# A layer-norm moved between engines and between steps of a pipelined transformer layer

**Profile.** How to read it: one execution, slowest core, us unless ns; L and a number is a source line. 1 busy time by engine, 2 the same in 40 slices (tenths; PEclk the granted TensorE clock), 3 DMA queues, 4 the chain that set the end, 5 groups by cost and what they waited for, 6 DMA issues and landing times.

```text
span 1512.2 us, 28386 instructions
## 1 busy us (share of the span) xinstructions
PE 1307.5 (86%) x9810; PEld 637.4 (42%) x9810; DVE 914.3 (60%) x1717; ACT 815.4 (54%) x1108; POOL 501.5 (33%) x776
## 2 busy tenths in 40 slices
PE   3356668899999989999999989999989989999998
PEld 1122233344443545344443535444443535444554
DVE  6644565665766675666766576666756576663351
ACT  2235455665747565665746565665746565566331
POOL 4244251523424151523424151523424151524110
PEclk9665769999999999999999999999999999999999
DMA  3110301203030302203030402203030401111200
GB/s 107 57 59 16 115 15 68 57 30 116 16 124 15 130 15 86 54 30 116 15 124 15 130 15 80 60 30 115 16 124 15 125 21 69 55 45 50 72 15 14
DMA packets 69267, 91.87 MB, mean 61 GB/s; under 512 B 11180, under 2 KB 40460, under 8 KB 69132
## 3 DMA queue, kind: packets, MB, share of 16 engines
q1 hardware_dynamic: 69132, 90.04, 18.4%
HBM read 36.97 MB, written 25.69 MB: 41 GB/s over the span
## 4 chain that ended last, share of the span: by engine, by line
PE 50%; DVE 16%; issue 12%; ACT 9%; DMA 7%; SPq 4%; POOL 1%; DVEq 0%; ACTq 0%; POOLq 0%
PE psC L1085 14%; PE psV L1033 10%; DMA x_in<-in_L_attn_x 6%; PE psA L940 5%; PE psC L1069 5%; PE psA L958 4%; DVE rm_off L749 4%; PE psC L1098 3%; PE psV L1049 3%; DVE rm_diag L756 3%; DVE rm_off L746 2%; ACT probs L503 2%; ACT y L484 2%; PE psB L1015 2%; SPq L310 1%
## 5 line engine op out<-in xcount | busy, mean ns | idle before, releaser
L503 ACT ACTIVATE probs<-psB,exp_scale 128x1024 f32<-128x1024 f32 x320 | 355.4, 1111 | 185.1 <-PE psB L1015 183.7
L1085 PE MATMUL psC<-h1h,w 128*128 128x512 f16 x1024 | 390.5, 381 | 7.4 <-issue 7.4
L1085 PE MATMUL psC<-h1l,w 128*128 128x512 f16 x1024 | 388.1, 379 | 0.0
L424 POOL TENSOR_SCALAR_AFFINE_SELECT probs<-probs 128x256 f32<-128x256 f32 (+1 forms) x448 | 196.5, 452 | 380.1 <-ACT probs L503 380.0
L432 POOL TENSOR_SCALAR_AFFINE_SELECT diag<-diag 128x1024 f32<-128x1024 f32 x128 | 140.6, 1099 | 509.5 <-ACT diag L511 508.0
L511 ACT ACTIVATE diag<-psA 128x1024 f32<-128x1024 f32 x128 | 131.1, 1024 | 204.6 <-PE psA L958 204.0
L746 DVE TENSOR_REDUCE rm_off<-psA 128x2 f32<-128x768 f32 x128 | 122.4, 956 | 148.5 <-PE psA L958 148.4
L958 PE MATMUL psA<-kS,qS 64*128 64x128 f16 (+2 forms) x1792 | 134.6, 255 | 78.9 <-DVE rm_off L747 37.0
L803 DVE SCALAR_TENSOR_TENSOR h2l<-psC,h2h 128x512 f16<-128x512 f32 x128 | 87.9, 687 | 184.3 <-ACT h2h L536 184.3
L1085 PEld LDWEIGHTS psC<-h1h,w 128*128 128x128 f16 x1024 | 99.7, 97 | 149.2 <-issue 61.5
L1033 PE MATMUL psV<-probs,vv 128*32 128x512 f32 (+3 forms) x2048 | 160.8, 457 | 1.6 <-POOL probs L424 1.2
(11 more groups left out here) (135 smaller groups left out, 1745.8 us busy)
## 6 DMA issues: line engine op xcount, KB each, us to landing
outs<-osum SPq DMA_DIRECT2D x64, 256.0 KB, 2.1
x_in<-in_L_attn_x SPq DMA_DIRECT2D x16, 512.0 KB, 8.3
qS<-qkh SPq DMA_DIRECT2D x32, 256.0 KB
kS<-qkh SPq DMA_DIRECT2D x32, 256.0 KB, 2.4
att<-outs SPq DMA_DIRECT2D x32, 256.0 KB
rsum<-recips SPq DMA_DIRECT2D x32, 256.0 KB
x<-in_L_attn_x SPq DMA_DIRECT2D x16, 512.0 KB, 6.7
out<-x SPq DMA_DIRECT2D x32, 256.0 KB, 2.2
```

The lines of the kernel that those rows point to most:

```text
L424: last = pool.affine_select(out=d, in_=d, compare_op=ALU.is_ge, fill=0.0, base=0, pattern=[[0, d.shape[1]], [1, P]], channel_multiplier=-1)
L503: act.activation(probs[:, slot(par, u), :, :], psB[:, :, :], ACT.Exp, scale=exp_scale[:, 0:1]).then_inc(s_exp, 1)
L1085: last = pe.matmul(c_bank(KF + m), w1[:, k, m * P:(m + 1) * P], h1[part][:, k, :], start=(k == 0 and part == 0), stop=(k == KF - 1 and par ...
```

**Starting point.**

| what | value |
|---|---|
| time, median of 3 (lowest to highest) | 1514.47 us (1512.63 to 1516.36) |
| the profiled execution's own time | 1513.94 us |
| its span | 1512.2 us |
| TensorE busy | 1307.5 us, 86% |
| VectorE busy | 914.3 us, 60% |
| ScalarE busy | 815.4 us, 54% |
| GpSimd busy | 501.5 us, 33% |
| mean granted TensorE clock | 0.954 |
| one iteration in the middle | 868.5 to 954.5 us, 86.0 us |

**Reference program.**

```python
def _layernorm(x, eps=1e-05):
    return (x - mean(x)) / jnp.sqrt(var(x) + eps)

xn = _layernorm(x)
q, k, v = heads(xn @ Wq + bq), heads(xn @ Wk + bk), heads(xn @ Wv + bv)
att = softmax(causal(q @ k.T * (1.0 / math.sqrt(Dh))))
y = (att @ v) @ Wo + bo
x = x + (y - mu) * rsqrt(var + EPS) * gamma + beta      # x1 in the kernel, mean and variance of y
z = _layernorm(x)                                       # z in the kernel
h = relu(s0 * [z, -z] @ sign(k0)) * 2
h = relu(s1 * h @ sign(k1)) * 2
out = x + s2 * h @ sign(k2)
```

**Modification.**

- y is centred and multiplied by gamma in one VectorE operation (`y_center`), which needs the mean alone; `residual` then multiplies by the power and adds x + beta in one more. ScalarE's and GpSimd's operations on y and the shift of y go.
- z is (x1 - mean) * power in one VectorE operation (`z_norm`), in place of ScalarE's; its shift goes.
- The two halves of the projection stand at steps 18 and 23 (19 and 22 before); the first product with v at step 28 (27 before, ahead of that step's score unit).
- Statistics, power and scaling of the next row's x stand at steps 54 to 75 (10 to 24 before).
- GpSimd's powers for y and z stand ahead of its masks of the same step.

```diff
-        PV_AT = [UNIT_AT[5 * g + 6] if 5 * g + 6 < NS else 82 for g in range(NG)]
-        X_STATS_AT, X_MEAN_AT, X_NORM_AT = (10, 11, 12, 13), 17, (18, 20, 22, 24)
-        DIVIDE_AT, PROJECT_AT = (15, 16), (19, 22)
-        Y_STATS_AT, Y_MEAN_AT, Y_NORM_AT = (22, 23, 25, 26), 32, (33, 34, 35, 36)
-        X1_AT, X1_STATS_AT, X1_MEAN_AT = (37, 39, 41, 43), (38, 40, 42, 44), 50
-        Z_NORM_AT, Z_AT, FINISH_AT = (51, 52, 53, 54), 56, (MIX_AT + 18, MIX_AT + 32)
+        PV_AT = [28] + [UNIT_AT[5 * g + 6] if 5 * g + 6 < NS else 82 for g in range(1, NG)]
+        DIVIDE_AT, PROJECT_AT = (14, 16), (18, 23)
+        Y_STATS_AT, Y_CENTER_AT = (21, 22, 26, 27), (29, 30, 32, 33)
+        X1_AT, X1_STATS_AT = (34, 36, 37, 39), (35, 37, 38, 40)
+        Z_NORM_AT, Z_AT, FINISH_AT = (48, 49, 51, 52), 56, (MIX_AT + 18, MIX_AT + 32)
+        X_STATS_AT, X_MEAN_AT, X_NORM_AT = (54, 55, 59, 60), 68, (69, 71, 73, 75)
...
-            def y_gamma(c, n):
-                pool.wait_ge(lny.s_out, NT * c + n + 1)
-                pool.tensor_tensor(y[:, n, :], y[:, n, :], gamma_r, ALU.mult).then_inc(s_yg, 1)
...
+                    if c is not None and step == Y_STATS_AT[-1] + 2:
+                        rstd(lny, c)
+                    if c is not None and step == Z_NORM_AT[0] - 2:
+                        rstd(ln2, c)
                     for u in range(NS):
                         if step == UNIT_AT[u]:
...
-                    if c is not None and step == Y_STATS_AT[-1] + 2:
-                        rstd(lny, c)
-                    for n in range(NT):
-                        if c is not None and step == Y_NORM_AT[n] + 1:
-                            y_gamma(c, n)
-                    if c is not None and step == X1_STATS_AT[-1] + 3:
-                        rstd(ln2, c)
...
-                        if c is not None and step == Y_NORM_AT[n]:
-                            norm_apply(lny, c, y, y, n)
-                        if c is not None and step == Z_NORM_AT[n]:
-                            norm_apply(ln2, c, y, x1[par], n)
...
+            def y_center(c, n):
+
+                dve.scalar_tensor_tensor(out=y[:, n, :], in0=y[:, n, :], scalar=lny.mv[:, n, 0:1], in1=gamma_r,
+                                         op0=ALU.subtract, op1=ALU.mult).then_inc(s_yc, 1)
+
             def residual(c, xr, n):
-                dve.wait_ge(s_yg, NT * c + n + 1)
+
+                if n == 0:
+                    dve.wait_ge(lny.s_rstd, c + 1)
+                dve.wait_ge(s_yc, NT * c + n + 1)
                 dve.wait_ge(s_xb, NT * c + n + 1)
-                dve.tensor_tensor(xr[:, n, :], y[:, n, :], xr[:, n, :], ALU.add).then_inc(s_x1, 1)
+                dve.scalar_tensor_tensor(out=xr[:, n, :], in0=y[:, n, :], scalar=lny.rstd[:, n:n + 1], in1=xr[:, n, :],
+                                         op0=ALU.mult, op1=ALU.add).then_inc(s_x1, 1)
+
+            def z_norm(c, xr, n):
+                if n == 0:
+                    dve.wait_ge(ln2.s_rstd, c + 1)
+                dve.tensor_scalar(y[:, n, :], xr[:, n, :], ln2.mv[:, n, 0:1], ln2.rstd[:, n:n + 1],
+                                  ALU.subtract, ALU.mult).then_inc(ln2.s_out, 1)
```

More of the change, by code:

```diff
@@ L175, in layer_kernel @@
         s_y = sem("y_ready")
-        s_yg = sem("y_times_gamma")
+        s_yc = sem("y_centred_times_gamma")
         s_x1 = sem("x1_ready")
@@ L847, in iteration @@
                                 norm_stats(lny, c, y, n)
+                            if step == Y_CENTER_AT[n]:
+                                y_center(c, n)
                             if step == X1_AT[n]:
                                 residual(c, xr, n)
+                            if step == Z_NORM_AT[n]:
+                                z_norm(c, xr, n)
                             if step == X1_STATS_AT[n]:
@@ L854, in iteration @@
                             norm_aggregate(lny, c)
-                        if step == Y_MEAN_AT:
-                            norm_shift(lny, c)
                         if step == X1_STATS_AT[-1] + 2:
                             norm_aggregate(ln2, c)
-                        if step == X1_MEAN_AT:
-                            norm_shift(ln2, c)
                         if step == Z_AT + 2:
```

**Estimate beforehand.** It took TensorE to bound the steady part, waiting about 7 of 86.0 us an iteration; 1.9 + 1.2 - 0.8 - 0.5 = 1.8 us over about 16 iterations, 28 us, gave 1486 us, range 1466 to 1508.

**After the run.** Faster: a run takes 2.2% less time than it did.

The changed kernel takes 1479.92 us, median of 4 (1478.19 to 1481.34), against 1513.55 us for the kernel before beside it, a difference of 33.6 us. The ratio is 0.9776, 95% interval 0.9755 to 0.9797.

A forecast was written before the change was run, and what follows sets the result against it.

The forecast's parts named there:

- The two waits at the projection: TensorE's waits for the bias add, 1.4 us, and the division, 0.5 us, both expected gone: 1.9 us an iteration.
- The wait of TensorE at the transposes of z: TensorE's 1.7 us wait for ScalarE's z, expected to shrink by 1.2 us, limited by h2's low half.
- The long reduction of score maxima: At line 749, two quarters of x1 and statistics stand ahead instead of one; TensorE's 0.6 us wait grows some 0.8 us.
- The norm of x at its new place: Between steps 54 and 75, where ScalarE and VectorE are busy most of 13.7 us: a cost of 0.5 us.
- 1.8 us an iteration over about 16, 28 us: Whole kernel: 1.9 + 1.2 - 0.8 - 0.5 = 1.8 us an iteration, over about 16 iterations 28 us, giving 1486 us.
- the four terms: Per iteration: projection waits 1.9 us and z wait 1.2 gained; line 749's reduction 0.8 and x's late norm 0.5 lost.
- the count: About 16 iterations, by which the forecast multiplied its gain of 1.8 us an iteration to get 28 us.
- The strongest way to the other side: First-layer evictions and x transposes at step 80 delayed 2 us or more, line 749 costing 1.5: 1520 us; slower 0.10.
- ScalarE's z operations delay h2: At z's transposes, h2's low half stands at 905.9 us behind ScalarE's z operations and moves by about 1.2 us.

**Why the prediction was right, with what it left out.**

The main cause of the measured 33.6 us (1513.55 to 1479.92) is the order of work. With the norm of x, the projection halves (with the first division) and the first product with v moved, and y and z normed as before, the kernel took 1485.98 us, 27.5 us less than before. TensorE's waits for the bias add and for the division, 31.9 us in the whole trace before, fell to 2.7 us there. y and z on VectorE, with their new steps and GpSimd's powers ahead of its masks, bring the last 6 us.

- *The two waits at the projection, for the bias add that frees its bank and for the division ahead of it, go: 1.9 us an iteration.* Right: 24.0 us in the steady stretch, over 12 iterations 2.0 each, went to none. The reason given, VectorE's unbroken work behind the statistics of x, was half of it. Moving the norm of x alone took the division's wait from 12.4 to 2.9 us, but the bias add's only from 19.5 to 13.8 (13.3 us gained). Moving the halves alone, with the first division and the first product, took the bias add's wait away and left 10.5 us for the division (9.4 us gained). Each wait needed its own move; the forecast had named both moves, without saying which does what. It said that a score unit comes between the halves; one stood there before, and the change puts a second.
- *The wait of TensorE at the transposes of z shrinks by 1.2 us, not by all of its 1.7, since the second transposed bank needs h2's low half.* Right in mechanism: that wait is now for h2's low half. It went from 20.6 to 9.1 us over 12 iterations, 1.0 us each.
- *The long reduction of score maxima (line 749 before, 753 after) costs 0.8 us more, with two quarters of x1 ahead of it.* Right: TensorE's wait for it went from 6.9 to 19.0 us, 1.0 us an iteration; in the middle iteration it went from 0.6 to 1.5 us. That it belongs to the norms on VectorE shows where all moves are made without them: 7.9 us.
- *The norm of x at its new place costs 0.5 us.* Right in size; the forecast named no wait for it. It was that for the shorter reductions, which rose from 4.5 to 10.8 us, 0.5 us an iteration, and by nearly as much (to 10.3) with the norm of x moved alone.
- *1.8 us an iteration over about 16, 28 us.* The iteration shrank by 1.86 us, and that the two agree so well is in part luck: the four terms as measured make (24.0 + 11.5 - 12.1 - 6.3) / 12 = 1.4 us. Of the rest 0.33 us is TensorE's counted busy time, which the forecast took as fixed (945.4 to 941.4 us over 12 iterations; why it fell was not shown), and 0.1 us is put down to no single wait. The step that was off is the count, which took the filling of the pipeline as more of the same: before the second inversion of the sums alone 7.6 us went. Among them is a wait of 5.2 us for the division, early in the pipeline, that is 1.9 us now. 22.3 us in 12 iterations and 2.7 at the end make up the rest.
- *The strongest way to the other side, late evictions in the first layer and at the transposes of x, 1520 us.* It did not come: TensorE's wait at the transposes of x is 4.8 us before and after in the steady stretch, its idle time ahead of the first layer's matmuls 1.3 us before and after, and the reductions take the 0.5 us above. The nearer danger stood elsewhere, and the forecast did not name it. The first product with v had moved behind its step's scores. With the product alone put back ahead of them the changed kernel took 1515.17 us, 35 us more and as slow as before the change, since VectorE then gets those scores 2.3 us later and has y's centring behind them; TensorE then waits up to 2.4 us an iteration for the next maxima, and part of the loss, 8.2 us in 12 iterations, is TensorE's busy time at a mean granted clock of 0.99 for 1.00. With y's norm on ScalarE and GpSimd the place did not matter so: with the norm of x late, the wait for those reductions was 10.3 us in the steady stretch with product and halves at their old or at their new steps. With the projection halves put back too it was 1530.04 us.
- *ScalarE's z operations delay h2.* Hardly, where z is done earlier: with z alone put back on ScalarE, at the changed steps, TensorE's wait at the transposes was 9.6 us, 9.1 in the changed kernel. Yet the kernel took 1509.54 us, 30 us more. TensorE waited 1.3 us an iteration for the copy of the diagonal scores behind z's operations, which the forecast had not looked at. The place is likely a part of that: the score unit of step 50 stands ahead of z's operations in the kernel before (steps 51 to 54; the copy starts at 900.89 us, z at 902.81), which has no such wait in its steady part, and behind the first two of them at the changed steps (48 to 52).

Open: what the last 6 us are. The waits of the two traces with and without the norms on VectorE cancel within a microsecond, and the iterations differ by 0.12 us. The move of the first product was not tried without that of the halves in the kernel before. GpSimd's powers ahead of its masks were not tried alone, and y and z were never undone together in the changed kernel's other tables.

**What to carry to other kernels.**

When engines run fixed lists in order, price a move by what stands behind it on each engine, not by its own duration: a product of 2.3 us moved by one step was worth 35 us here, once y's norm had come to stand behind its scores on VectorE. Two waits on one path may each need a move of their own, and one move can bring a wait that the other takes away (16.9 us for the long reduction with the halves apart alone, 7.9 with the norm of x late too), so try each alone and each undone. Count the filling of a pipeline apart from its steady part: here it held 7.6 of 32.6 us.

**What the runs showed of the hardware.**

Some VectorE operations from SBUF to SBUF last longer beside GpSimd. In the changed kernel the sum of the variance and epsilon, 128x4, takes 0.17 us when y is normed and 0.92 us in z's norm of the same iterations. It ends (790.38 + 0.92 = 791.30 us) as GpSimd's mask does (790.18 + 1.09 = 791.27). The two timelines, VectorE's first:

```profile
790.38 0.92 DVE L582 TENSOR_SCALAR ve_ln<-mv_ln 128x4 f32<-128x4 f32 x1
```

```profile
790.18 1.09 POOL L428 TENSOR_SCALAR_AFFINE_SELECT diag<-diag 128x1024 f32<-128x1024 f32 x1 [2.91 <-ACT diag L504]
```

The Trainium skill, "SBUF — State Buffer", section "SBUF: two separate sides", calls the port pair that VectorE and GpSimd share "an exclusive lock, not a bandwidth split": a VectorE operation in a two-port mode, or with two SBUF inputs against a GpSimd operation that reads SBUF, or the GpSimd operation, whichever starts first, has the pair for its whole instruction, with the other held until it ends. The trace agrees here, as the two ends 0.03 us apart show. Likewise z's four quarters took 2.30 us (879.20 to 881.50) beside masks that began at 879.86 and 880.90 us, where one quarter is 0.41 us at the median and four so 1.6. Two centrings of y took 2.17 us where the first product with v was put back alone, beside a mask of 1.28 us, and 0.87 us elsewhere. The statistics of x at 882.63 us took their usual 0.41 us beside masks from 882.41 to 883.18 us. So a move to VectorE also has to find a place beside GpSimd's work.
